# A two-layer model on eight cores: token tiles turned one by one, low terms of tokens last, exactness asked later, new orders of work

**Profiler page.** How to read it: one execution, slowest core, us unless ns; L and a number is a source line. 1 busy time by engine, 2 the same in 40 slices (tenths; PEclk the granted TensorE clock), 3 DMA queues, 4 the chain that set the end, 5 groups by cost and what they waited for, 6 DMA issues and landing times.

```text
span 141.1 us, 2534 instructions; the slowest of 8 cores (139.5 to 141.1 us)
## 1 busy us (share of the span) xinstructions
PE 120.2 (85%) x876; PEld 93.3 (66%) x876; DVE 100.9 (72%) x217; ACT 92.6 (66%) x166; POOL 57.5 (41%) x108
## 2 busy tenths in 40 slices
PE   6595958987995599999999999999999999699610
PEld 4384836877784377847578545579899988588400
DVE  0359668939889665969969769799965037499960
ACT  3444687897769559956996989663915502967341
POOL 7200120077168338720299424100067603357681
PEclk9999996899999999999999999999999999999996
DMA  4999999991000000000297000000000000000022
GB/s 110 199 311 325 314 331 216 298 315 52 0 7 0 5 5 2 0 0 0 78 331 225 2 0 0 7 0 0 0 5 0 0 0 5 0 2 0 0 84 74
DMA packets 3983, 11.65 MB, mean 83 GB/s; under 512 B 512, under 2 KB 2048, under 8 KB 3584
## 3 DMA queue, kind: packets, MB, share of 16 engines
q1 hardware_dynamic: 3968, 11.44, 26.7%
HBM read 10.92 MB, written 0.52 MB: 81 GB/s over the span
## 4 chain that ended last, share of the span: by engine, by line
PE 62%; ACT 9%; DMA 7%; DVE 7%; POOL 4%; issue 4%; SPq 4%; POOLq 0%; DVEq 0%
PE bank L427 37%; DMA stage_a<-in_up0b 7%; PE bank L478 7%; PE bank L605 5%; PE bank L596 3%; PE bank L615 2%; PE bank L623 2%; PE bank L587 2%; DVE hsl L910 1%; ACT xn L793 1%; SPq L369 1%; ACT ffn_w L710 1%; PE bank L644 1%; POOL rs_ffn L1207 1%; ACT hat L799 1%
## 5 line engine op out<-in xcount | busy, mean ns | idle before, releaser
L1221 POOL TENSOR_TENSOR hl<-h,hh 128x256 f16<-128x256 f32 x20 | 16.3, 823 | 12.1 <-ACT hh L784 12.1
L768 ACT ACTIVATE sg<-bank,cols 128x256 f32<-128x256 f32 x20 | 9.3, 470 | 7.5 <-PE bank L427 7.4
L427 PE MATMUL bank<-th,ffn_w 128*128 128x256 f16 x60 | 12.3, 284 | 1.7 <-issue 1.3
L999 DVE SCALAR_TENSOR_TENSOR h<-bank,cols,sg 128x256 f32<-128x256 f32 (+1 forms) x24 | 11.1, 478 | 3.6 <-ACT sg L768 3.5
L1295 POOL TENSOR_TENSOR yy<-yy,zs 128x512 f32<-128x512 f32 x4 | 5.4, 1344 | 15.2 <-DVE yy L1133 15.2
L427 PE MATMUL bank<-tl,ffn_w 128*128 128x256 f16 x44 | 10.9, 279 | 0.0
L427 PE MATMUL bank<-fc_hi,ffn_w 128*128 128x256 f16 x64 | 10.8, 272 | 0.0
L427 PE MATMUL bank<-th,up_hi 128*128 128x256 f16 x44 | 9.9, 273 | 0.2 <-DVE tl L910 0.2
L427 PE MATMUL bank<-tl,up_hi 128*128 128x256 f16 x44 | 9.9, 273 | 0.0
L427 PE MATMUL bank<-early,attn_w 128*128 128x256 f16 x72 | 8.2, 273 | 1.7 <-DVE early L910 1.7
L1203 POOL TENSOR_SCALAR ve_attn<-mv_attn 128x2 f32<-128x2 f32 x2 | 0.5, 234 | 22.4 <-DVE mv_attn L958 22.4
(11 more groups left out here) (209 smaller groups left out, 372.1 us busy)
## 6 DMA issues: line engine op xcount, KB each, us to landing
stage_c<-in_dn SPq DMA_DIRECT2D x2, 768.0 KB, 10.9
stage_a<-in_up SPq DMA_DIRECT2D x1, 1408.0 KB, 7.7
stage_b<-in_fc SPq DMA_DIRECT2D x1, 1024.0 KB, 18.6
stage_a<-in_fc SPq DMA_DIRECT2D x1, 1024.0 KB, 7.7
stage_a<-in_up0b SPq DMA_DIRECT2D x1, 896.0 KB, 10.2
decay<-in_wssm SPq DMA_DIRECT2D x1, 776.0 KB, 14.1
early<-in_xt SPq DMA_DIRECT2D x2, 256.0 KB, 5.4
stage_a<-in_up0a SPq DMA_DIRECT2D x1, 512.0 KB, 7.0
```

The lines of the kernel that those rows point to most:

```text
L427: op = mm(dst, left, right, start=first and n == 0, stop=last and n == len(pairs) - 1, skip_group_check=True)
L768: nc.scalar.activation(sg[:, q % 3, :], src[:, 0:HT], ACT.Silu, scale=scale[:, 2 * p:2 * p + 1]).then_inc(f["sg"], 1)
L999: v.scalar_tensor_tensor(out=h32[p0:P, q % 3, :], in0=src[p0:P, c0:c0 + HT], scalar=scale[p0:P, t:t + 1], in1=sg[p0:P, q % 3, :], op0=ALU. ...
L1221: g.tensor_tensor(hl[:, p, tokens(h)], h32[:, q % 3, :], hh[:, p, tokens(h)], ALU.subtract).then_inc(f["hl"], 1)
```

**Starting point.**

- time, median of 3 runs: 143.79 us (143.59 to 144.89)
- the profiled execution's own time: 142.82 us
- its span on the slowest core: 141.1 us
- TensorE busy: 120.2 us (85%), 876 matmuls
- VectorE busy: 100.9 us (72%)
- ScalarE busy: 92.6 us (66%)
- GpSimd busy: 57.5 us (41%)
- TensorE busy of each 10 us, from 0 to 60 us: 7.22, 7.50, 8.59, 8.31, 6.67, 9.95
- TensorE busy of each 10 us, from 60 to 130 us: 10.00 five times, 9.88, 8.71
- TensorE busy from 130 us to the end: 3.37 of 11.10 us
- granted clock from 20 to 30 us, and in the other stretches to 130 us: 0.83, and 1.00

**Reference program.**

```python
# 1: linear attention
q, k, v = x @ Wq.T, x @ Wk.T, x @ Wv.T
x = norm(x + (q * cumsum(k * v, tokens) * sqrt(256) / 512) @ Wo.T)
# 2: gated feed-forward, hidden 704, weights are integers less 128, times a scale per row
x = norm(x + qlinear(silu(qlinear(x, wq_gate)) * qlinear(x, wq_up), wq_down))
# 3: state-space block (8 heads of 64, state 64) beside an MLP of 1024
hs = norm(x) * ln_w + ln_b
z, xb, B, C, dt = split(hs @ W_in)
dt = softplus(dt + dt_bias); dA = exp(-dt * exp(A_log))
state_t = state_(t-1) * dA_t + dt_t * x_t B_t;  y_t = state_t C_t + D * x_t
yg = y * silu(z)
x = norm(x + (yg * rsqrt(mean(yg * yg) + eps) * norm_w) @ W_out
           + gelu(hs @ fc1 + b1) @ fc2 + b2 + x)      # the block's own residual, too
# 4: gated feed-forward, hidden 704, weights -1, 0 or 1, times a scale per row
x = norm(x + (silu(x @ gate.T * gs) * (x @ up.T * us)) @ down.T * ds)
```

**Modification.** Six things change together. (1) The turns "tr" and "tq" go tile by tile, each tile in a PSUM bank of its own, and norm, turn, high and low part are signalled per tile. (2) In every split product the low tokens' terms come last, and the product starts once the high tokens are there. In the down and fc2 products they follow one k-tile behind. (3) In the first feed-forward the branch on exactness moves from behind the fourth up product to behind the first down product, so that up0 (0, 4), up0 (0, 5) and down0 (0) run with the low weights in all cases. (4) The product for the chunk states (128 x 512, of which half was used) becomes two of 64 rows x 256 columns. (5) The last tile's final norm is done on VectorE, its variance plus epsilon too. (6) All four engines get new orders of steps.

```diff
     "pe": [
-        ("k", 0), ("v", 0), ("q", 0), ("out", 0), ("k", 1), ("v", 1), ("q", 1), ("tr", 0), ("out", 1), ("up0", 0, 0),
-        ("up0", 0, 1), ("up0", 0, 2), ("up0", 0, 3), ("restsum", 0), ("branch", 0), ("up0", 0, 4), ("up0", 0, 5),
-        ("tr", 1), ("down0", 0), ("up0", 1, 0), ("up0", 1, 1), ("up0", 1, 2), ("up0", 1, 3), ("up0", 1, 4),
-        ("up0", 1, 5), ("hs", 0), ("down0", 1), ("join", 0), ("small", 0), ("z", 0), ("bc", 0, 0), ("bc", 0, 1),
-        ("hs", 1), ("bc", 0, 2), ("z", 1), ("decays", 0), ("spread", 0), ("small", 1), ("bc", 1, 0), ("z", 2),
-        ("pairs", 0), ("z", 3), ("spread", 1), ("bc", 1, 1), ("decays", 1), ("ds", 0), ("pairs", 1), ("yi", 0),
-        ("fc1", 0), ("bc", 1, 2), ("spread", 2), ("yx", 1), ("fc1", 1), ("yi", 1), ("turned", 0), ("fc1", 2),
-        ("fc1", 3), ("pairs", 2), ("fc1", 4), ("ds", 1), ("spread", 3), ("turned", 1), ("fc1", 5), ("fc1", 6),
-        ("pairs", 3), ("yx", 2), ("ds", 2), ("fc1", 7), ("wout", 0), ("yi", 2), ("fc2", 0), ("yx", 3), ("yi", 3),
-        ("turned", 2), ("fc2", 1), ("turned", 3), ("tq", 0), ("restsum", 1), ("wout", 1), ("branch", 1),
+        ("k", 0), ("v", 0), ("q", 0), ("k", 1), ("v", 1), ("out", 0), ("q", 1), ("out", 1), ("tr", 0), ("up0", 0, 0),
+        ("up0", 0, 1), ("up0", 0, 2), ("up0", 0, 3), ("up0", 0, 4), ("up0", 0, 5), ("down0", 0), ("restsum", 0),
+        ("tr", 1), ("branch", 0), ("up0", 1, 0), ("up0", 1, 1), ("hs", 0), ("up0", 1, 2), ("up0", 1, 3),
+        ("up0", 1, 4), ("up0", 1, 5), ("small", 0), ("bc", 0, 0), ("z", 0), ("bc", 0, 1), ("down0", 1), ("join", 0),
+        ("bc", 0, 2), ("decays", 0), ("spread", 0), ("pairs", 0), ("spread", 1), ("z", 1), ("pairs", 1), ("hs", 1),
+        ("ds", 0), ("yi", 0), ("bc", 1, 0), ("small", 1), ("bc", 1, 1), ("yi", 1), ("yx", 1), ("bc", 1, 2),
+        ("decays", 1), ("z", 2), ("z", 3), ("spread", 2), ("spread", 3), ("fc1", 0), ("pairs", 2), ("ds", 1),
+        ("fc1", 1), ("fc1", 2), ("fc1", 3), ("turned", 0), ("turned", 1), ("yi", 2), ("ds", 2), ("fc1", 4),
+        ("fc1", 5), ("pairs", 3), ("yx", 2), ("wout", 0), ("fc1", 6), ("fc1", 7), ("yx", 3), ("fc2", 0),
+        ("turned", 2), ("yi", 3), ("fc2", 1), ("turned", 3), ("restsum", 1), ("tq", 0), ("wout", 1), ("branch", 1),
...
-        ("hi", "wk"), ("split", 0), ("hi", "wv"), ("hi", "wq"), ("k", 0), ("hi", "up0a"), ("split", 1),
-        ("rest", "up0a"), ("hi", "up0b"), ("k", 1), ("xa", 0), ("hi", "dn0"), ("tr", 0), ("hi", "wssm"), ("hi", "wz"),
-        ("rest", "up0b"), ("up0", 0, 0), ("up0", 0, 1), ("rest", "dn0"), ("uph0", 0, 1), ("up0", 0, 2),
...
+        ("hi", "wk"), ("split", 0), ("hi", "wv"), ("hi", "wq"), ("k", 0), ("split", 1), ("hi", "up0a"), ("k", 1),
+        ("hi", "up0b"), ("hi", "dn0"), ("xa", 0), ("tr", 0), ("rest", "up0a"), ("hi", "wz"), ("up0", 0, 0),
+        ("rest", "up0b"), ("uph0", 0, 1), ("up0", 0, 1), ("up0", 0, 2), ("up0", 0, 3), ("uph0", 0, 2), ("uph0", 0, 3),
+        ("up0", 0, 4), ("up0", 0, 5), ("uph0", 0, 4), ("uph0", 0, 5), ("rest", "dn0"), ("hi", "wssm"), ("xa", 1),
...
-        ("lo", "wk"), ("split", 0), ("lo", "wv"), ("lo", "wq"), ("v", 0), ("cum", 0), ("vh", 0), ("lo", "up0a", 0),
-        ("lo", "up0a", 1), ("split", 1), ("res", 0), ("stats", "attn", 0), ("v", 1), ("cum", 1), ("vh", 1),
-        ("lo", "up0b", 0), ("lo", "up0b", 1), ("tr", 0), ("lo", "up0b", 2), ("res", 1), ("lo", "dn0", 0),
-        ("lo", "dn0", 1), ("lo", "dn0", 2), ("stats", "attn", 1), ("up0", 0, 0), ("up0", 0, 1), ("exact", 0),
...
+        ("lo", "wk"), ("split", 0), ("lo", "wv"), ("lo", "wq"), ("split", 1), ("v", 0), ("cum", 0), ("vh", 0),
+        ("v", 1), ("cum", 1), ("res", 0), ("stats", "attn", 0), ("vh", 1), ("lo", "up0b", 0), ("lo", "up0a", 0),
+        ("lo", "up0a", 1), ("lo", "up0b", 1), ("tr", 0), ("lo", "dn0", 0), ("lo", "up0b", 2), ("res", 1),
+        ("up0", 0, 0), ("lo", "dn0", 1), ("stats", "attn", 1), ("up0", 0, 1), ("up0", 0, 2), ("lo", "dn0", 2),
+        ("up0", 0, 3), ("up0", 0, 4), ("up0", 0, 5), ("sum0", 0), ("exact", 0), ("stats", "ffn0", 0), ("tr", 1),
...
+        ("sum1", 3), ("stats", "ffn1", 3), ("last", 3),
...
-    "tr": lambda h: [f"tr{h}"], "up0": lambda h, p: [f"up0_{h}_{p}"], "down0": lambda h: [f"down0_{h}"],
+    "tr": lambda h: [f"tr{i}" for i in range(h * TPH, (h + 1) * TPH)], "up0": lambda h, p: [f"up0_{h}_{p}"], "down0": lambda h: [f"down0_{h}"],
...
-            def three(dst, lh, ll, rh, rl, first, last):
-
-                pairs = [(lh, rh)] + ([(lh, rl)] if rl is not None else []) + ([(ll, rh)] if ll is not None else [])
+            def products(dst, pairs, first, last):
+
+                pairs = [(left, right) for left, right in pairs if left is not None and right is not None]
                 for n, (left, right) in enumerate(pairs):
                     op = mm(dst, left, right, start=first and n == 0, stop=last and n == len(pairs) - 1,
                             skip_group_check=True)
@@ -431,29 +432,46 @@
             def low_of(w, *at):
                 return None if w in skipped else lo[w][at]
 
-            def channel_tiles(dst, columns, act_h, act_l, tok, needs=None):
+            def channel_tiles(dst, columns, act_h, act_l, tok, low_ready):
 
                 n = tok.stop - tok.start
                 for j, (w, c0) in enumerate(columns):
                     for k in range(KD):
-                        if needs and j == 0:
-                            needs(k)
-                        last = three(dst[:, j * n:(j + 1) * n], hi[w][:, k, c0:c0 + P], low_of(w, slice(None), k, slice(c0, c0 + P)),
-                                     act_h[:, k, tok], act_l[:, k, tok], j == 0 and k == 0, k == KD - 1)
+                        high, low = hi[w][:, k, c0:c0 + P], low_of(w, slice(None), k, slice(c0, c0 + P))
+                        products(dst[:, j * n:(j + 1) * n], [(high, act_h[:, k, tok]), (low, act_h[:, k, tok])],
+                                 j == 0 and k == 0, False)
+                low_ready()
+                for j, (w, c0) in enumerate(columns):
+                    for k in range(KD):
+                        last = products(dst[:, j * n:(j + 1) * n], [(hi[w][:, k, c0:c0 + P], act_l[:, k, tok])], False,
+                                        k == KD - 1)
                 return last
 
-            def token_tile(dst, i, act_h, act_l, w, c0, n):
+            def token_tile(dst, i, act_h, act_l, w, c0, n, low_ready):
 
                 for k in range(KD):
-                    last = three(dst, act_h[:, k, tile_tokens(i)], act_l[:, k, tile_tokens(i)],
-                                 hi[w][:, k, c0:c0 + n], lo[w][:, k, c0:c0 + n], k == 0, k == KD - 1)
+                    high = act_h[:, k, tile_tokens(i)]
+                    products(dst, [(high, hi[w][:, k, c0:c0 + n]), (high, lo[w][:, k, c0:c0 + n])], k == 0, False)
+                low_ready()
+                for k in range(KD):
+                    last = products(dst, [(act_l[:, k, tile_tokens(i)], hi[w][:, k, c0:c0 + n])], False, k == KD - 1)
                 return last
 
-            def token_rows(dst, which, act_h, act_l, w, needs, mixed=False):
+            def token_rows(dst, which, act_h, act_l, w, high_ready, low_ready, mixed=False):
 
                 nk = WEIGHTS[w][0]
+
+                def low_terms(k):
+                    low_ready(k)
+                    for j, i in enumerate(which):
+                        op = products(dst[:, j * D:(j + 1) * D], [(act_l[:, k, tile_tokens(i)], hi[w][:, k, :])], False,
+                                      k == nk - 1)
+                    return op
+
                 for k in range(nk):
-                    needs(k)
+                    if mixed and k == nk - 1:
+                        low_terms(k - 1)
+                    high_ready(k)
                     for j, i in enumerate(which):
                         d, first = dst[:, j * D:(j + 1) * D], k == 0 and j == 0
                         if mixed and k == nk - 1:
@@ -465,9 +483,11 @@
                                 last = mm(d, act_h[HALF:P, k, tile_tokens(i)], lo[w][HALF:P, k, :], start=False,
                                           stop=True, skip_group_check=True)
                         else:
-                            last = three(d, act_h[:, k, tile_tokens(i)], act_l[:, k, tile_tokens(i)], hi[w][:, k, :],
-                                         low_of(w, slice(None), k), first, k == nk - 1)
-                return last
+                            high = act_h[:, k, tile_tokens(i)]
+                            products(d, [(high, hi[w][:, k, :]), (high, low_of(w, slice(None), k))], first, False)
+                    if k and not (mixed and k == nk - 1):
+                        low_terms(k - 1)
+                return last if mixed else low_terms(nk - 1)
 
...
+            def transposes_by_tile(which, h, src, tile_ready):
+                for i in tiles(h):
+                    dst = fill(f"{which}{i}")
+                    pe.wait_ge(tile_ready, i + 1)
```

(139 more changed lines are left out.)

**Forecast.** TensorE was taken as never stopping between about 50 and 121 us, so only less work gains there. Terms 3.3 + 0.7 + 1.5 + 0.3 - 2.0 + 1.0 - 0.8 + 1.0 = 5.0 us: 143.8 to 138.8 us, range 135.8 to 142.6.

**After the run.** Run time went up by 5.0%.

The changed kernel takes 151.25 us (median of 4 runs, 150.35 to 152.09) where the kernel before took 143.98 us in the same comparisons (143.59 to 144.89): ratio 1.0495, 95% interval 1.0414 to 1.0575, so 7.3 us slower. The profiled execution of the change took 150.35 us.

The account below looks back on a forecast made before the run.

Parts of the forecast that it names:

- the price of the branch: At the exactness question: a gap of 1.3 us, staying in part behind the two transposes, with 0.3 us saved.
- The front: First 50 us: 3.3 us back from waits for gated sums and normed attention rows, plus 0.7 us of clock.
- Exactness asked late: First feed-forward: 18 more low-weight matmuls at 0.11 us each cost 2.0 us; 0.3 us of the gap is saved.
- Waits for low terms: Waits for normed feed-forward rows and smaller ones for low terms: 1.5 us back, as three products begin on the high part.
- The middle and the end: State products give 1.0 us, new waits beside first scans and step sizes cost 0.8, the last tile's norm gives 1.0.
- State products: Middle: 0.86 us each; cut into two column halves, three give back up to 1.3 us, counted as 1.0.
- new waits for data in the middle: Middle: first scans and step sizes have less work beside them, costing 0.8 us.
- the last tile's norm: End: variance and shift leave GpSimd, the last norm goes on VectorE; 1.0 us gained.
- The strongest way to the slow side: Dense middle: five data waits of about 1.5 us plus 2.0 us of low-weight products, near 146; slower by over 1%: 0.09.

**Why the prediction was wrong.**

**The forecast.** It was 138.8 us, between 135.8 and 142.6, 5 us faster. Measured: 151.25 us against 143.98.

**The main cause, absent from the sum.** The change lets two transfers, of 1408 and 768 KB, run at the moment when TensorE jumps over the unused side of the exactness branch. TensorE then stands still for 4.1 us on the slowest core (2.7 to 4.5 us on the others), and works behind it at half its clock for over six microseconds: from the first product behind the jump to the end of the second W_out product it takes 65.1 us, against 61.9 us with the transfers held. Three runs show it. With ScalarE's copy of the first of these weights moved to a later place, in preparation, the kernel took 151.1 us; with that and the two transfers held until the jump was past, 144.9 us, and the standstill fell to at most 0.9 us; with the branch taken out and the transfers left, 144.9 us and no standstill. The hold gave back 3.2 us of standstill (4.1 to 0.9) and 3.2 us of clock behind it, 6.4 us by the traces of the slowest cores and 6.3 us by the times, and left the kernel level with the one before (ratio 0.9993). The step of the forecast that failed is the price of the branch: it took the 1.3 us gap in the trace of before, at the branch's head, for all of it, put the jump at the branch's end at nothing, and did not ask what the reordered steps would set going beside it. In that trace the join cost at most 0.6 us, and the DMA engines were quiet there (share 0.02).

What TensorE waits for is shown by the records of the instruction queue (q8, about 16 KB each). In the changed kernel one starts 0.1 to 1.9 us after the last product ahead of the jump has ended, on the slowest core at 57.5 us, in a microsecond in which the transfers' queue holds 96.6% of the DMA engines' time. With the transfers held one starts 1.6 to 2.5 us before that product's end. In both, TensorE goes on 1.5 to 1.7 us after the record has ended, on all eight cores. So the transfers make the fetch late, by 2 to 4 us, and TensorE late with it. The Trainium skill, page "Runtime: NRT & Kernel Launch", section "Instruction fetch mechanics", says that a taken branch whose target lies outside the instruction pages held "forces a DMA fetch of the target page before execution can continue". The trace of the changed kernel agrees: on no core does the product behind the jump start before the record's end. The records do not name their engine; that these are TensorE's is read from the fixed distance. When the fetch was asked for is in no record, so its time in the queue is not measured, and what fills the 1.5 to 1.7 us stays open. In the kernel before, TensorE went on 0.2 to 1.1 us before such a record ended, so no wait for a fetch shows at its join; that the changed one waits may come from what now stands between branch and join, which no run tested.

**The front: counted 4.0 us, got 0.1.** The step was that k and v of the second half ahead of the first output product return 3.3 us of waits and 0.7 us of clock. The wait ahead of the output products did fall, from 3.1 to 1.5 us, but the new order of ScalarE put the copy of the down weights, whose transfer lands at 20.5 us, before the norm of the attention rows. The wait for these rows rose from 2.1 to 3.5 us, the first up product started at 24.4 us instead of 24.5, and the clock was at half its speed (0.51) until 29.4 us, where it had come back by 26 us; 3.4 us more at half speed are a loss of about 1.7 us, an estimate from these times. So on the slowest core the front did not gain, it lost. With that copy behind the norm the turns came up to 2.1 us earlier, but the products behind them at most about 1 us, on two cores over 1 us later, and the time did not move: 151.3 us. On one core 2.6 us were won up to the jump, and the standstill there, longer by 2.2 us, took most of it back. The forecast took a freed wait for gained time without following which wait ends next.

**Exactness asked late: counted 1.7 us lost, measured 3.3.** The 18 products with low weights were priced at 2.0 us, less 0.3 for the gap. Alone in the kernel before it costs 2.3% (1.0 to 3.6), 3.3 us. The 2.0 us for the products agree with the traces, where products of this size start 0.11 us apart; what failed was the rest: the trace shows 1.1 us more of waits for GpSimd's low parts and 1.2 us more for the low part of the turned rows, where the gap of 1.3 us at the branch is gone, 1.0 us of loss beside the products.

**Waits for low terms: counted 1.5 us, the size right, the place in part not.** Those for low parts (hl, hsl, tl) fell from 2.9 to 0.4 us in the rows, and one of 1.1 us for a high part came in their place: 1.4 us. But the wait for the feed-forward's normed rows, which was to shrink too, stayed: 1.7 to 1.6 us. That the sizes agree is in part luck.

**The middle and the end: sizes near, one term missing.** State products fell from 0.86 to 0.58 us, 0.84 us for three, where 1.0 was counted. The 0.8 us of new waits for data in the middle did not come: between the join and the second W_out product TensorE has no wait for data, with the transfers held as without. From the second W_out product's end to the end of the span there were 24.7 us before and 23.5 us after, 1.2 us less, where 1.0 was counted for the last tile's norm. The part that this norm is in, from the last product's end (130.6 and 138.8 us) to the end of the span, gave 0.7 us of it; the rest lies ahead of it, and the agreement is in part luck.

**Where the gain would have gone without the standstill.** With the transfers held, the changed kernel equals the kernel before (ratio 0.9993, 0.9931 to 1.0055). By addition, what the middle, the end and the low terms give (0.8 + 1.2 + 1.4 us by the rows above) is about what the late question takes in the kernel before (3.3 us). This is argued and not shown: in the changed kernel the late question meets other waits. With the changed functions under the old orders of steps, and the question at its old place, a gain was not resolved (ratio 0.984, 0.954 to 1.0145).

The strongest way to the slow side was given as a chain of data waits in the middle, near 146 us. The kernel did come out slower, but by another mechanism, and those waits did not appear.

**What to carry to other kernels.**

A branch on an engine can need the DMA engines too: look in the trace at what transfer will run at its head and at its join, and whether a record of the instruction queue stands there. Holding two large transfers until the join was past cost one wait here and gave 6.3 us. When an order of steps changes, ask for each transfer that waits for a buffer when it will now start, since an engine off TensorE's path decides that. Price an engine's standstill with the clock behind it, and count a removed wait as gain only up to the next wait that ends beside it.

**What the runs showed of the hardware.**

The same jump cost TensorE 0.2 to 0.9 us with the DMA engines quiet and 2.0 to 5.6 us with transfers of 1408 and 768 KB under way (eight cores, three kernels). In both cases TensorE went on 1.5 to 1.7 us after the end of a 16 KB record of the instruction queue. Without the jump, such records (one from 56.2 to 57.8 us on the slowest core) held up nothing, though the same transfers ran. A standstill of 4.1 us was followed by the clock's lower level (0.50, 1.2 GHz) for over 6 us with TensorE fully busy; a pause of 0.9 us was followed by no loss of clock. One 128 x 512 float32 product with 128 rows of output, cut into two of 64 rows x 256 columns, went from 0.86 to 0.58 us, where half of that time would be 0.43.
